# Matmuls of ones into dead banks ahead of five kinds of TensorE waits in a two-layer attention and expert kernel

## What was changed

Five batches of matmuls of ones (128 x 128, bf16, 128 columns) are inserted in TensorE's program, before waits. Each writes a bank whose content the next stage overwrites: 24 before each ranking but the first two, 24 before the transposition of early tile 0, 60 before half 0 of the hidden layer of early tile 0, 40 before the wait for the slot tables, and 30 between the first slot's transposition and its hidden layer. The waits for the bank (`ringed`) come before the inserted matmuls. No result changes.

```diff
             def ranked(b):
                 bank = ringed("ranks", b)
+                if b not in FIRST_ROUTED:
+                    keep_going(24, bank)
                 pe.wait_ge(chosen_done, CHOICE[2, b] + 1)
...
             def fore_turn(i):
+                bank = ringed("fore_rows", i)
+                if i == 0:
+                    keep_going(24, bank)
                 pe.wait_ge(fore_loaded[i], 16)
-                bank = ringed("fore_rows", i)
                 transposed(bank, [fore_rows[i]])

             def fore_hidden(i, h):
                 read_of(pe, "fore_rows", i)
+                bank = ringed("fore_hidden", i, h)
+                if (i, h) == (0, 0):
+                    keep_going(60, bank)
                 pe.wait_ge(fore_weights[fore_room(i)], 32)
-                bank = ringed("fore_hidden", i, h)
...
+            keep_going(40, ps_s)
             pe.wait_ge(tables, 2)
             rows_transposed(16)
+            keep_going(30, ps_s)
             hidden(0)
             rows_transposed(32)
```

## The program it belongs to

```python
x = x + xcond0(layernorm(x), ctx, ...)     # attention to 64 context rows, 16 heads
x = x + ffn0(layernorm(x), W_r, W_k, W_v)  # sigmoid(r) * (relu(k)^2 @ W_v), inputs mixed with the row before
x = x + xcond1(layernorm(x), ctx, ...)
x = x + moe(layernorm(x), W1, b1, W2, b2, Wr, br)

def moe(x):                                # 8 experts, top 2, hidden width 1024
    logits = xf @ Wr + br
    probs = softmax(logits)
    topw, topi = top_k(probs, 2)
    topw = softmax(topw)
    comb = zeros.at[arange(T)[:, None], topi].add(topw)
    h = gelu(einsum('td,edf->etf', xf, W1) + b1[:, None, :])
    eo = einsum('etf,efd->etd', h, W2) + b2[:, None, :]
    return einsum('etd,te->td', eo, comb)
```

## Baseline

| part of the span, us | TensorE busy, us | granted TensorE clock (1 is full) | DMA busy share |
|---|---|---|---|
| 0 to 8 | 4.31 | 1.00 | 0.74 |
| 220 to 230 | 9.99 | 1.00 | 0.22 |
| 240 to 245 | 3.31 | 0.50 | 0.88 |
| 250 to 255 | 2.02 | 0.50 | 0.86 |
| 255 to 260 | 0.69 | 0.50 | 0.36 |
| 260 to 265 | 0.21 | 0.50 | 0.85 |
| 265 to 270 | 3.05 | 0.50 | 1.04 |
| 270 to 275 | 4.43 | 0.72 | 1.00 |
| 285 to 290 | 5.00 | 1.00 | 0.67 |
| 295 to 300 | 1.94 | 1.00 | 1.08 |
| 300 to 305 | 2.82 | 0.51 | 1.08 |
| 335 to 560 | 224.20 | 1.00 | 0.23 |

### One profiled run, no edit

The page is one execution under the profiler, slowest core; times in us unless marked ns, Lnnn a source line. Parts: engine busy times, 40 slices in busy tenths (PEclk is TensorE's granted clock), DMA queues, the critical chain, the costliest instruction groups (busy, mean ns, idle before and its releaser), DMA issues.

```text
span 576.1 us, 17619 instructions
## 1 busy us (share of the span) xinstructions
PE 526.3 (91%) x5654; PEld 450.0 (78%) x5655; DVE 333.6 (58%) x996; ACT 287.8 (50%) x704; POOL 167.1 (29%) x305
## 2 busy tenths in 40 slices
PE   6899999999999999735969999999999999999990
PEld 4577668777778778534959999999999999999980
DVE  5476687788687888876122544444444444444430
ACT  3478778678775776611422444444444444444440
POOL 3020423342154227457221222222222222222221
PEclk9799999999999999765998999999999999999996
DMA  6999994000001012879298222222222222222211
GB/s 191 333 333 333 334 344 155 3 2 2 2 2 39 2 43 79 265 270 320 72 358 274 35 35 36 37 36 36 37 37 37 37 37 37 37 37 37 37 19 18
DMA packets 51666, 63.04 MB, mean 109 GB/s; under 512 B 3095, under 2 KB 47648, under 8 KB 51491
## 3 DMA queue, kind: packets, MB, share of 16 engines
q1 hardware_dynamic: 38232, 44.02, 24.3%
q0 software_dynamic: 7152, 9.38, 9.8%
q10 hardware_dynamic: 6234, 8.98, 4.5%
HBM read 32.79 MB, written 29.58 MB: 108 GB/s over the span
## 4 chain that ended last, share of the span: by engine, by line
PE 87%; DVE 5%; issue 3%; DMA 1%; ACT 1%; ACTq 1%; POOL 1%; DVEq 0%; POOLq 0%
PE ps_s L1133 23%; PE ring L1143 21%; PE ring L997 5%; PE ring L1026 5%; PE ring L966 5%; PE ring L951 4%; PE ring L1011 4%; PE ps_s L988 2%; PE ring L1044 2%; PE ring L1055 2%; PE ring L1034 2%; PE ring L1093 2%; PE ring L1102 2%; PE ring L944 1%; PE ring L1119 1%
## 5 line engine op out<-in xcount | busy, mean ns | idle before, releaser
L1133 PEld LDWEIGHTS ps_s<-oT,x 128*128 128x128 f32 x1152 | 136.1, 194 | 5.0 <-issue 2.5
L1133 PE MATMUL ps_s<-oT,x 128*128 128x128 f32 x1152 | 136.6, 278 | 2.6 <-ACT oT L879 2.6
L1143 PE MATMUL ring<-experts,probsT 128*128 x576 | 130.4, 379 | 0.8 <-DVE gates L1495 0.8
L736 POOL DMA_INDIRECT out_x<-onorm,slot_tok x36 | 60.5, 1679 | 206.6 <-DVE onorm L1497 206.6
L1143 PEld LDWEIGHTS ring<-experts,probsT 128*128 128x128 f32 x576 | 106.7, 190 | 14.2 <-issue 1.2
L890 ACT ACTIVATE probsT<-ps_s,cols 128x128 f32<-128x128 f32 x288 | 92.8, 367 | 39.2 <-PE ring L1143 29.9
L1454 DVE COPY x<-experts 128x512 f32 x144 | 62.6, 476 | 38.7 <-PE ps_s L1133 37.6
L879 ACT ACTIVATE oT<-ring 128x256 f32<-128x256 f32 x36 | 13.8, 384 | 123.4 <-PE ring L1119 118.9
L680 POOL TENSOR_SCALAR veps<-mv 128x1 f32<-128x1 f32 (+1 forms) x52 | 11.7, 225 | 137.0 <-DVE mv L1210 134.9
L799 ACT ACTIVATE probs<-experts 128x512 f32<-128x512 f32 x64 | 38.9, 632 | 11.4 <-DVE experts L1243 11.1
L1239 DVE TENSOR_REDUCE smax<-ps_s 128x16 f32<-128x1024 f32 x32 | 38.4, 1201 | 10.2 <-PE ps_s L988 10.1
(11 more groups left out here) (186 smaller groups left out, 701.0 us busy)
## 6 DMA issues: line engine op xcount, KB each, us to landing
routed_rows<-empty SPq DMA_DIRECT2D x1, 17550.0 KB, 66.3
experts<-in_w SPq DMA_DIRECT2D x12, 1024.0 KB, 10.6
experts<-in_w ACTq DMA_DIRECT2D x8, 1024.0 KB, 10.2
xn<-routed_rows SPq DMA_DIRECT2D x39, 130.0 KB, 2.1
x<-in_x SPq DMA_DIRECT2D x4, 512.0 KB, 8.5
out_x<-x SPq DMA_DIRECT2D x4, 512.0 KB, 3.7
experts<-in_mats SPq DMA_DIRECT2D x3, 512.0 KB, 4.8
b_rows<-in_vecs SPq DMA_DIRECT2D x1, 1024.0 KB, 10.1
```

The source lines that it names most:

```text
L736: pool.indirect_dma_start(out=out, out_offset=bass.IndirectOffsetOnAxis(ap=slot_tok[:, 0:1], axis=0), in_=ysb[:, :], in_offset=None, compu ...
L1133: mm = pe.matmul(hidden_chunk(k), w1s[:, c, k * P:(k + 1) * P], xgT[:, c, :], start=(c == 0), stop=(c == C - 1))
L1143: pe.matmul(ps_y[:, 0:D], hidT[:, k, :], experts[:, bass.ds(e * EW + (C * FF + k * D), D)], start=(k == 0), stop=(k == KF - 1)).then_inc(y ...
```

## Forecast, written ahead of the run

TensorE was taken to bound the kernel here. Batches of 60, 40 and 30 add 2.9, 2.1 and 1.1 us, +6.1 to the first slot's end; 1.6 come back, leaving +4.5: 582.1 us, range 579.5 to 585.5.

## Measured

The kernel now needs 1.1% more time.

The kernel with the change took 582.95 us (median of 8 runs, 581.56 to 585.26) against 577.24 us for the kernel before in the same comparison (574.97 to 579.81). The ratio is 1.0106, 95% interval 1.0081 to 1.0131: slower by 4.7 to 7.6 us. The profiled execution took 584.22 us, 1.3 us above the median of its kernel, with a span of 582.5 us.

The account below looks back on a forecast made before the run.

Parts of the forecast that it names:

- The step that mattered most: Early tile 0: half 1 is issued before half 0, so the batch of 60 comes at 270.9 us, behind the wait.
- The size of that step: Batch of 60 in early tile 0: takes about 3.8 us, saves 0.9 behind it, so +2.9 us.
- The saving of 0.9 us: Early tile 0, behind the batch of 60: the clock rises near 272.4 us, so the next 2.86 us run at full clock.
- the 102 ns of a matmul of ones at the kernel's start: Ones from 2.6 to 6.6 us: 102 ns each, taken as half clock; 53 ns estimated at full clock.
- its rival of ones at 102 ns at full clock: All batches of ones: if each matmul costs 102 ns at full clock too, some 587 us; no separate chance given.
- +2.1 and +1.1 us predicted: Around the first slot's transposition: batch of 40 has no wait, +2.1 us; batch of 30 costs 1.6 against 0.54 us wait, +1.1.
- 1.6 us of the whole sum: Behind the first slot: load issue 1 to 2 us shorter, second slot's products up to 1.9 us shorter; 1.6 us back expected.
- the three batches of 24 no price: Rankings and first early transposition: batches stand in waits; last ranking 1 to 2 us late, but 6.69 us idle follows, no end cost.
- the clock would be low again when the weights landed: Before the batch of 60, early tile 0: the clock stays low after nearly 5 us of idling.
- The way to no loss: Early tiles through second slot: full clock holds (2.8 and 1.9 us back), load issue shrinks 2 us; about 577.3 us; same 0.07.

## Looking back

### Why the prediction was right, and where its steps were off

The forecast was a slower kernel, 582.1 us with a range of 579.5 to 585.5; it took 582.95 us. The main cause is the one it named: batches of ones were put where TensorE doesn't wait, in the chain from the early tiles to the first slot. With the batch of 60 alone the kernel was slower by 0.53% (0.38 to 0.68), 3.1 us; with those of 40 and 30 alone by 0.26% (0.05 to 0.47), 1.5 us. Together that is 0.79% of the measured 1.06%, or 4.6 of 5.7 us, where the forecast had 4.5. The 0.27% that are left are within the noise of the three comparisons (an estimate from their intervals gives plus or minus 0.36%), and no step of the prediction stands for them.

The step that mattered most was to read the order of the stages instead of the code's intent. The batch of 60 carries the index of half 0 of the first early tile, but the list of stages issues half 1 first, and half 1 is what waits for the weights. So the batch comes when the wait is over. This is shown by the kernel with these 60 matmuls moved before half 1 and all others left out: 576.87 us, 0.9987 of the kernel before (0.9963 to 1.001), against 1.0053 behind the wait. The price is the place, not the work.

The size of that step: the prediction had +2.9 us, 3.8 for the ones less 0.9 for faster products behind them. In the full change the stretch from half 1 to tile 1 grew from 7.41 to 9.63 us (+2.22), with the batch alone to 10.47 us (+3.06). A matmul of ones at the full clock took (276.50 - 273.15) / 60 = 56 ns, where 53 were estimated. The Trainium skill, "TensorE: Matmul & The Clock Gate", "Wait — 56ns, not 53.3ns?", gives 55.6 ns from start to start at 128 columns at full clock; the trace agrees.

The saving of 0.9 us came as booked: half 0 took 2.00 us instead of 2.86. It counts in the change because half 0 ends last there. ScalarE's copy that the hidden layer of tile 1 waits for has to wait, by the kernel's own semaphores, until both halves are done, and it stands behind ScalarE's gelus for half 1; in the rows below, first of before, then of after, it follows the gelus directly before the change and waits 2.20 us for TensorE after it.

```profile
273.90 0.40 ACT L853 ACTIVATE xn<-ring 128x256 f32<-128x256 f32 x1
```

```profile
278.61 0.38 ACT L853 ACTIVATE xn<-ring 128x256 f32<-128x256 f32 x1 [2.20 <-PE ring L1099]
```

Without ones behind the wait the same saving is worth nothing. Half 0 took 1.95 us in two kernels (with the batches of 24 alone, and with those of 40 and 30 alone), and tile 1 still began after 7.33 and 7.31 us, against 7.41 before: TensorE then waited 1.6 us for ScalarE. Between half 1 and tile 1 stands ScalarE's chain of a table load (1.28 us), four gelus (1.14 us) and a copy (0.40 us). The load's length agrees with the 1283 ns that the Trainium skill gives in "ScalarE: Activation LUTs", "What ACT_TABLE_LOAD costs". So the clock's worth in this stretch is capped: with the 60 matmuls in the wait TensorE saved 2.8 us and tile 1 began 1.55 us sooner.

The prediction took the 102 ns of a matmul of ones at the kernel's start for the half clock, although the granted clock reads 1.00 from 0 to 8 us. The later rows bear out the pace: at granted 0.50 a batch of 24 took 2.72 us, 113 ns each with the last one's tail, and at 1.00 it is the 56 ns above. That also rules out its rival of ones at 102 ns at full clock, some 587 us. Why the reading at the start says 1.00 stays open.

The batches of 40 and 30, around the first slot's transposition, were sized rightly: +2.1 and +1.1 us predicted, +2.24 and +0.97 measured. The prediction let 1.6 us of the whole sum come back behind the first slot; the full change's trace gave 1.71 us back up to the second slot's start (7.89 to 6.18). Its reason was that ScalarE's load issues would be shorter with the transfers in front of them further along, and that was right only for these two batches. ScalarE issues the expert weights in two groups of four loads (W1 and W2 of two experts each), the first during the early tiles, the second behind the first slot's gelu, and copies the second slot's rows only after the second group. Matmuls inserted between the groups let the first group drain: the last two issues took 1.20 and 0.68 us with the batches of 40 and 30 alone, instead of 2.43 and 1.59, and from the first to the second slot's hidden layer it took 7.56 us (8.04 with everything in), where six traces without these two batches show 9.69 to 11.54. The batch of 60 stands ahead of the first group and delays both, and nothing came back behind it: 11.54 us with it alone, 9.75 before. So in the full change the 1.6 us were the right amount, and their source is the two later batches alone.

The prediction gave the three batches of 24 no price. With them alone the kernel was slower by 0.31% (0.15 to 0.47), yet with the last one alone it measured 0.9989 (0.9961 to 1.0017) and with the first two alone 0.9989 (0.9969 to 1.001). So a price for the three together was measured and none for any part. The two last figures come from another chip than the first, which may be part of it. The trace of the three together lost its time in ScalarE's load issues (5.94 us, 4.54 before), a length that also varied from 4.48 to 6.32 us over the other traces without the batches of 40 and 30. The delayed last ranking is not behind it as far as the traces go: in that of the three together it started 0.05 us after the choice it ranks, and in the full change's it came 2.7 us late and the first slot still had no wait. Whether the moved transfers or the spread of executions is behind the 0.31% stays open, and so does the late landing of the weights (269.41 us, 2.46 us later than before) in the one trace of the full change. Where the forecast of 4.5 us comes near the measured 5.7 us, it does so by the batches of 60, 40 and 30; for the rest it had no term.

That the clock would be low again when the weights landed was right: with the last batch of 24 done at 262.7 us, it fell to 0.53 by 266 to 267 us, and the first products took 3.68 us as before (3.76). The way to no loss that the prediction named, a full clock through the early tiles and the second slot and 2 us less of load issue, with 577.3 us as its price (its terms add up to 577.0), didn't come: the second slot's products took 6.12 us, against 5.77, mostly at 1.2 GHz in both.

### What to carry to other kernels

Filler matmuls cost nothing only in front of the stage that really waits (0.9987 of the time before there, 1.0053 behind the wait), so look up in the trace which instruction carries the idle time, and put them before that one; a static order of stages need not follow the indices. Ask next what a full clock would bring there: if another engine's chain (here ScalarE's table load and gelus) ends last, TensorE's gain stops at it. And a delay can cost less than its length where it falls between a burst of transfers and the next wait on it (3.2 us of ones, 1.5 us measured, 0.3 to 2.7), and costs its full length where it moves the burst too (3.06 us in the stretch, 3.1 us measured, 2.2 to 3.9).

### What the hardware showed beside that

- The granted clock stayed at 1.00 through 3.17 us of idling with the batch of 60 in the wait (ones until 263.9 us, next products at 267.0 us, 2.05 us for 16 matmuls against 3.76). In the full change, with 24 ones until 262.7 us and the next products 6.5 us away, it didn't: it read 1.00 until 266 us, 0.53 in the microsecond behind it, and 0.50 then.
- A load's issue on ScalarE can hold the engine for microseconds, and the copy behind it waits. The third issue of the second group took 2.35 to 4.20 us in the six kernels without the batches of 40 and 30, whereas the first of each group took 0.37 to 0.40. Where the earlier loads had nearly drained it was shorter, but still longer than the first: 1.64 us in the full change (DMA busy share 0.29 in the microsecond before it) and 1.20 us with the batches of 40 and 30 alone.
- The awaited weights landed within a band of some 2 us over seven kernels' traces (265.5 to 267.2 us), and the runs of the kernel before spread over 5 us (575.3 to 580.5), so a part of a change worth 0.3% is hard to tell from none: the intervals here are 0.15 to 0.28% to either side.
